# Attention scores of a step issued for four banks together, masks in row groups, part of the row maxima on GpSimd, and a new order

### What is the reference?

```python
q = (x @ Wq + bq)...  # 32 heads of 8
k, v = ...            # 8 heads of 8, each used by 4 query heads
q, k = rope(q), rope(k)
scores = jnp.einsum('bhqd,bhkd->bhqk', q, k_rep) / scale
scores = jnp.where((kpos > qpos)[None, None], -jnp.inf, scores)
attn = jax.nn.softmax(scores, axis=-1)
out = jnp.einsum('bhqk,bhkd->bhqd', attn, v_rep)
return out.transpose(0, 2, 1, 3).reshape(B, T, C) @ Wo + bo
```

### Which lines change?

**Scores.** `st` is now one event per step. TensorE waits until both exponentials of the step before are done, and issues all four scores; `ex` is ScalarE's part, still by pairs, each after its own two scores.

**Masks of the scores.** On a diagonal step 16 matmuls go ahead of the scores. `mask_rows` is the mask's 128 query rows cut into four blocks of 32 and laid down four times, once in each group of 32 partitions. For each block b and each bank gl, 32 rows by 128 columns of mask (stationary) meet a 32-row identity, repeated for the four query heads, and write the block's 32 queries of that bank. They don't wait for `q2`. `mask_rows` lies in the tail of `R1`; VectorE converts it to bfloat16 once, in projection 2, from `rot_a`, filled by four more transfers at the start. `maskb` keeps one mask.

**Maxima.** For tiles 4 to 7 VectorE still takes the larger of two parts, in place. GpSimd does the rest: copy to float16 in column 24, and the rest in column 25. The sign has moved into the keys, whose columns hold -1.0. The low half of the attention output (`f2a`) is GpSimd's as well.

**Order.** `LEAN` has 29 entries in place of 20, up to 13 in size. The planner has new costs, charges `SWITCH` = 0.1 when TensorE changes between scores, values and the rest, and holds `o` in a stream of its own.

```diff
+SWITCH = 0.1
...
-    streams = [[] for _ in range(9)]
+    streams = [[] for _ in range(10)]
...
-                streams[3] += [("st", n, pair, 2 * i + g, g, kt, i) for pair in range(2)]
+                streams[3].append(("st", n, 2 * i + g, g, kt, i))
+                streams[3] += [("ex", n, pair, 2 * i + g, g, kt, i) for pair in range(2)]
...
         if kind == "mx":
-            return [(DVE, 0.8, [])]
+            if ORDER[t // 2] < 4:
+                return [(POOL, 0.8, [("m", *last_m[t])])]
+            return [(DVE, 0.2, [("m", *last_m[t]), ("mx", t - 1)]), (POOL, 0.8, [])]
...
-            diag = e[5] == ORDER[e[6]]
-            return [(PE, 0.65 if diag else 0.22, [("q2", e[3]), ("st", e[1] - 1, e[2])]),
-                    (ACTE, 1.0, [("pvn", e[1] - 2)])]
+            diag = e[4] == ORDER[e[5]]
+            return [(PE, 0.55 if diag else 0.23, [("q2", e[2]), ("ex", t - 1, 0), ("ex", t - 1, 1)])]
+        if kind == "ex":
+            return [(ACTE, 1.0, [("st", t), ("pvn", t - 2)])]
         if kind == "pv":
-            return [(PE, 1.0, [("st", t, 1), ("o", e[2] - 1), ("pj", e[4])])]
+            return [(PE, 0.87, [("ex", t, 1), ("o", e[2] - 1), ("pj", e[4])])]
...
         if kind == "f2a":
-            return [(ACTE, 0.45, [("f1", 2 * t + 1)]), (DVE, 0.45, [])]
+            return [(ACTE, 0.45, [("f1", 2 * t + 1)]), (POOL, 0.75, [])]
...
-            sp.dma_start(maskf, mask_in).then_inc(s_late, 16)
+            sp.dma_start(maskf, mask_in[:, 0, :]).then_inc(s_late, 16)
+            for gl in range(GLO):
+                sp.dma_start(mask_rows_f[ROW * gl:ROW * (gl + 1)],
+                             mask_in[:, 0, :].rearrange("(b q) n -> q b n", q=ROW)).then_inc(s_late, 16)
...
-                    nc.gpsimd.memset(kaug[:, :, :, 24:26], 1.0)
+                    nc.gpsimd.memset(kaug[:, :, :, 24:26], -1.0)
...
+            for kind, p in pool_events:
+                if kind == "mx":
+                    u, t, h = p, ORDER[p // 2], slice(UH * (p % 2), UH * (p % 2 + 1))
+                    m_all = m_part[:, h, 0]
+                    if t >= 4:
+                        wholes += 1
+                        pool.wait_ge(s_whole, wholes)
+                    else:
+                        taken(pool, last_m[u])
+                    nc.gpsimd.tensor_copy(qaug[:, t, h, 24], m_all).then_inc(s_mhi, 1)
+                    highs += 1
+                    pool.wait_ge(s_mhi, highs)
+                    nc.gpsimd.tensor_tensor(qaug[:, t, h, 25], m_all, qaug[:, t, h, 24], ALU.subtract).then_inc(s_m, 1)
+                elif kind == "f2a":
+                    pool.wait_ge(s_ohi, p + 1)
+                    nc.gpsimd.tensor_tensor(o_hl[:, 1], o_tok[:], o_hl[:, 0], ALU.subtract).then_inc(s_olo, 1)
...
+                    if t == 2:
+                        link(nc.vector.tensor_copy(mask_rows, mask_rows_f))
...
-                    link(nc.vector.tensor_scalar(qaug[:, t, h, 24], m_all, -1.0, None, ALU.mult))
-                    nc.vector.scalar_tensor_tensor(out=qaug[:, t, h, 25], in0=m_all, scalar=-1.0,
-                                                   in1=qaug[:, t, h, 24], op0=ALU.mult,
-                                                   op1=ALU.subtract).then_inc(s_m, 1)
+                    nc.vector.tensor_tensor(m_part[:, h, 0], m_part[:, h, 0], m_part[:, h, 1],
+                                            ALU.max).then_inc(s_whole, 1)
...
-                elif kind == "f2a":
-                    dve.wait_ge(s_ohi, t + 1)
-                    nc.vector.tensor_tensor(o_hl[:, 1], o_tok[:], o_hl[:, 0], ALU.subtract).then_inc(s_olo, 1)
...
                     if n >= 1:
-                        pe.wait_ge(s_exp, 2 * (n - 1) + pair + 1)
-                    if kt == 0 and pair == 0:
+                        pe.wait_ge(s_exp, 2 * n)
+                    if diag:
+                        for b in range(GLO):
+                            for gl in range(GLO):
+                                rows, cols = slice(ROW * gl, ROW * (gl + 1)), slice(ROW * b, ROW * (b + 1))
+                                nc.tensor.matmul(
+                                    bank[gl].rearrange("p (j n) -> p j n", j=GQ)[:, :, cols], mask_rows[rows, b, :],
+                                    identb[rows, ROW * gl:ROW * (gl + 1)].unsqueeze(1).to_broadcast([ROW, GQ, ROW]),
+                                    start=b == 0, stop=False, skip_group_check=True)
+                    if kt == 0:
                         taken(pe, ("q2", u))
-                    for gl in (2 * pair, 2 * pair + 1):
+                    for gl in range(GLO):
                         rows = slice(ROW * gl, ROW * (gl + 1))
                         ins = nc.tensor.matmul(bank[gl], kT[rows, gh * GLO + gl, kt * P:(kt + 1) * P],
-                                               qT2[rows, u % 4, :, :], start=True, stop=kt != t)
-                    for gl in (2 * pair, 2 * pair + 1):
-                        if kt == t:
-                            ins = nc.tensor.matmul(bank[gl].rearrange("p (j n) -> p j n", j=GQ), identb[:],
-                                                   maskb[:, 1, :].unsqueeze(1).to_broadcast([P, GQ, P]),
-                                                   start=False, stop=True)
-                    ins.then_inc(s_st, 1)
+                                               qT2[rows, u % 4, :, :], start=not diag, stop=True,
+                                               skip_group_check=True)
+                        if gl % 2:
+                            ins.then_inc(s_st, 1)
```

More of the change, by code:

```diff
@@ L88, in attention_schedule @@
             streams[0].append(("m", k, i, piece))
+            last_m[2 * i + piece[0] // UH] = (k, i, piece)
             k += 1
@@ L106, in attention_schedule @@
                     if last[3] == ORDER[last[4]]:
-                        streams[3].append(("o", last[1]))
+                        streams[9].append(("o", last[1]))
                 last = (n, 2 * i + g, g, kt, i)
@@ L111, in attention_schedule @@
         streams[2] += [("f1", 2 * i + 1), ("f2a", i), ("f2b", i), ("f3", i)]
-    streams[3] += [("pv",) + last, ("o", last[1])]
+    streams[3].append(("pv",) + last)
+    streams[9].append(("o", last[1]))
     streams[4] = [("va", 1), ("sd", 0)] + [("nm", p) for p in range(TT - 1)]
@@ L177, in start @@
         begin = free[engine]
+        if engine == PE and order[PE] and mode.get(e[0], 0) != mode.get(order[PE][-1][0], 0):
+            begin += SWITCH
         if j:
@@ L207, in attention_schedule @@
         if final:
-            done[e] = done[e if e[0] != "st" else e[:3]] = now = begin + cost + 0.15
+            done[e] = done[e[:{"st": 2, "ex": 3}.get(e[0], len(e))]] = now = begin + cost + 0.15
             if e[0] == "pv":
@@ L212, in attention_schedule @@
                     done["last_pv", e[2]] = now
-            if e[0] == "st" and e[2] == 1 and e[5] == ORDER[e[6]]:
+            if e[0] == "ex" and e[2] == 1 and e[5] == ORDER[e[6]]:
                 done["last_st", e[3]] = now
@@ L431, in build @@
         s_m = sem("s_m")
+        s_whole = sem("s_whole")
+        s_mhi = sem("s_mhi")
         s_st = sem("s_st")
@@ L437, in build @@
         s_olo = sem("s_olo")
-        N_CONST, N_LATE = 2 * 16, 2 * 16
+        N_CONST, N_LATE = 2 * 16, (2 + GLO) * 16
         jobs = staging_jobs()
@@ L877, in _ @@
                                          ACT.Copy).then_inc(free_of(e), 1)
-                elif kind == "st":
+                elif kind == "ex":
                     n, pair = e[1], e[2]
```

37 lines of the change are left out of this document (17 added, 20 removed), and 8 rows, old and new, of the table LEAN.

### What does the profiler show before the change?

The page is one execution under the profiler, slowest core; times in us unless marked ns, Lnnn a source line. Parts: engine busy times, 40 slices in busy tenths (PEclk is TensorE's granted clock), DMA queues, the critical chain, the costliest instruction groups (busy, mean ns, idle before and its releaser), DMA issues.

```text
span 680.0 us, 14568 instructions
## 1 busy us (share of the span) xinstructions
PE 574.7 (85%) x4310; PEld 306.2 (45%) x4310; DVE 512.2 (75%) x1521; ACT 405.3 (60%) x830; POOL 244.9 (36%) x201
## 2 busy tenths in 40 slices
PE   3897488999931898999999999999979998999960
PEld 2353355776620343333322323334334655777750
DVE  6689867885749558888898889887747574888864
ACT  5467657765622457775746777677775334666640
POOL 3388416888862000000000000000012773888880
PEclk9899879999875569999999999999988997999995
DMA  5299897876773067462202220222200334999969
GB/s 179 78 302 351 292 291 135 138 143 119 97 124 124 0 209 219 142 190 79 79 1 80 79 78 1 80 80 79 79 1 19 114 128 113 162 148 150 145 70 263
DMA packets 78299, 87.71 MB, mean 129 GB/s; under 512 B 5905, under 2 KB 72337, under 8 KB 78226
## 3 DMA queue, kind: packets, MB, share of 16 engines
q1 hardware_dynamic: 55104, 54.93, 26.5%
q0 software_dynamic: 16608, 21.77, 19.6%
q10 hardware_dynamic: 6514, 10.10, 4.9%
HBM read 33.15 MB, written 53.62 MB: 128 GB/s over the span
## 4 chain that ended last, share of the span: by engine, by line
PE 60%; DVE 13%; issue 7%; ACT 7%; POOL 6%; DMA 5%; SPq 1%; ACTq 0%; DVEq 0%; POOLq 0%
PE psum L1319 16%; PE psum L1564 10%; PE psum L1534 9%; PE psum L1547 5%; POOL xg_dram L697 5%; PE psum L1530 3%; DVE W_ex L1067 3%; PE psum L1551 3%; PE psum L1367 2%; DVE m_part L1270 2%; DMA acc_dram<-R,add_to 2%; DMA R<-acc_dram 2%; ACT W_ex L738 2%; PE psum L1409 1%; PE psum L1410 1%
## 5 line engine op out<-in xcount | busy, mean ns | idle before, releaser
L1270 DVE TENSOR_REDUCE m_part<-psum 128x1 f32<-128x512 f32 (+3 forms) x304 | 182.3, 655 | 33.0 <-PE psum L1534 31.6
L708 POOL DMA_INDIRECT acc_dram<-R,add_to x94 | 148.9, 1584 | 64.7 <-DVE R L1128 43.8
L883 ACT ACTIVATE R<-psum 128x1024 f32<-128x1024 f32 x144 | 141.1, 1022 | 44.0 <-PE psum L1547 33.3
L1319 PE MATMUL psum<-W_ex,R 128*128 x564 | 105.1, 325 | 4.9 <-ACT R L797 4.7
L724 POOL TENSOR_TENSOR R<-R 128x256 f16<-128x256 f32 x6 | 3.9, 667 | 286.7 <-ACT R L865 286.7
L1534 PE MATMUL psum<-kT,qTs 128*128 128x512 f16 (+3 forms) x384 | 99.1, 332 | 1.9 <-DVE m_part L1270 1.2
L697 POOL DMA_INDIRECT xg_dram<-R,o_tok x64 | 73.0, 1141 | 49.0 <-DVE o_tok L1022 30.1
L1564 PE MATMUL psum<-R,vals 128*32 128x512 f32 x576 | 76.7, 604 | 0.4 <-ACT oT L891 0.2
L1319 PE MATMUL psum<-xT,W_sh 128*128 128x512 f16 x264 | 67.3, 409 | 6.0 <-DVE R L1078 3.1
L1319 PEld LDWEIGHTS psum<-W_ex,R 128*128 128x128 f16 x564 | 52.6, 101 | 28.5 <-issue 6.6
L811 ACT ACTIVATE R<-R 128x176 f16<-128x176 f32 x94 | 32.9, 350 | 47.1 <-DVE R L1098 45.9
(11 more groups left out here) (196 smaller groups left out, 1002.4 us busy)
## 6 DMA issues: line engine op xcount, KB each, us to landing
xg_dram<-pad_sb SPq DMA_DIRECT2D x16, 1296.0 KB, 6.6
R<-xg_dram SPq DMA_DIRECT2D x88, 144.0 KB, 3.1
kT<-w_dram ACTq DMA_DIRECT2D x15, 512.0 KB, 5.1
R<-acc_dram SPq DMA_DIRECT2D x24, 256.0 KB, 5.3
acc_dram<-rot_b SPq DMA_DIRECT2D x3, 1152.0 KB, 9.1
acc_dram<-ex SPq DMA_DIRECT2D x6, 576.0 KB, 3.5
xg_dram<-pad_sb SPq DMA_DIRECT2D x17, 144.0 KB
kT<-w_dram SPq DMA_DIRECT2D x4, 384.0 KB, 5.9
```

What stands on the lines that cost most here:

```text
L708: nc.gpsimd.indirect_dma_start(acc_dram[f][n % NA], bass.IndirectOffsetOnAxis(ap=add_to[:, n % 8:n % 8 + 1], axis=0), y_sb[:, n % 4, :], N ...
L883: nc.scalar.activation(prob[:, n % 2, 2 * pair:2 * pair + 2, :].rearrange("p g n -> p (g n)"), psum[:, 1024 * pair:1024 * (pair + 1)], ACT ...
L1270: nc.vector.tensor_reduce(m_part[:, h:h + heads, kt // 4], ps, axis=AX.X, op=ALU.max).then_inc(free_of(e), 1)
L1319: ins = nc.tensor.matmul(o, stat(a, k), mov(b, k), start=first and n == 0, stop=last and n == 3 * k_parts - 1, **kw)
```

### How long did it take before?

| | |
|---|---|
| time, median of 3 runs | 680.17 us (678.83 to 680.18) |
| the profiled execution | 681.94 us, of it the span of the core 680.0 us |
| busy in the span: TensorE matmuls | 574.7 us (85%) |
| VectorE | 512.2 us (75%) |
| ScalarE | 405.3 us (60%) |
| GpSimd | 244.9 us (36%) |
| mean granted TensorE clock | 0.915 of full speed |

### What was predicted before the run?

TensorE's issue bounds attention, VectorE next. -15.7 (TensorE) - 0.5 (VectorE) + 1.5 (GpSimd) + 0.25 (last output tile) = -14.5 us: 667.4 profiled, 665.7 as a median; range 656 to 676.

### What happened to the run time?

Run time went down by 1.3%.

The changed kernel took 671.24 us, the median of 4 runs (667.24 to 672.39), against 679.5 for the kernel before (4 runs, 678.19 to 680.18): a ratio of 0.9873, 95% interval 0.9838 to 0.9907. It is 8.3 us faster; the forecast was 14.5 faster, with a range of 656 to 676. The profiled execution took 672.39, of it a span of 670.4, 9.6 under that of before.

A forecast was written before the change was run, and what follows sets the result against it.

The forecast's parts named there:

- the main term: Attention on TensorE: 17.4 us less to do, paid at nine tenths, 15.7 us faster, four fifths from the masks.
- split or not: Diagonal steps: each of the 16 costs 2 x 0.76 = 1.52 us now, whether its two pairs are apart or adjacent.
- Rival 1: Diagonal steps: small masks run one after another, 1.83 us per step; kernel 3 us slower, 683; chance 0.06.
- It is on the chain for nine tenths of the time: Attention: TensorE's share of the chain that ended last, used to turn 17.4 us saved into 15.7 us.
- I take 0: Joined scores: waiting for both exponentials of the step before costs nothing; the other end was 23.3 us.
- Rival 3: Attention: VectorE or ScalarE's round trip becomes the bound, half the saving shows, about -7, 673; chance 0.15.
- the hand-over: GpSimd's maxima before the transposed queries: 0.1 us of latency for each of 16, 1.5 us slower.
- VectorE's relief: Maxima and attention output: VectorE loses 10.3 us, gains about 0.6; at 4.9% of the chain, 0.5 us faster.
- The bounds of 0.28 and 1.33 us: Maxima on GpSimd: lowest and highest time for a pair of small operations, against 0.43 now.
- the cover I named: Between a unit's last maximum and its transposed queries, other TensorE work hides most of GpSimd's latency.
- rival 2: Scores: 24 formerly split steps each wait a full exponential, 23.3 us; kernel 8.8 us slower, 689; chance 0.05.
- Rival 4: Attention: the new order also closes waits for ScalarE and GpSimd's charge is nil, -23 us, 657; chance 0.17.

The follow-up runs named there:

- the old start: Changed kernel with the joined old order for the first two tiles and the new order after: 665.07 us (6 runs), ratio 0.9822 to the kernel before.

### Why was the prediction right or wrong?

**Right: what bounds, and by which pieces.** TensorE's own time sets the stretch: 188.5 of 199.9 us after, 203.4 of 210.5 before. The measured time lies in the range, and the gain is 8.3 us where I forecast 14.5; the main term was too large, and a loss at the start was missed.

**Right, and undersized: the pieces.** A diagonal step went from 1.52 to 0.55 where I took 0.65, and a joined step saves 0.31 where I took 0.27. My 17.4 us over all of attention should have been 16 x 0.97 + 13 x 0.31 = 19.5, and about 1 more because "split or not" was wrong: side by side, two masked pairs cost 1.6 to 1.7 and not 1.52, in 5 of the 16 steps. Rival 1 is refuted: the masks run beside each other. The overhead per matmul that the Trainium skill states ("TensorEngine Tiling (Array Packing)", Instruction Overhead) would have given 672, which is near the result, but not for that reason: sixteen masks took 0.18 us, less than the estimate of 0.4 for the overhead alone.

**Wrong: "It is on the chain for nine tenths of the time", and with it the waits, "I take 0".** This is the term that was mis-sized. I paid TensorE's whole saving out at one rate, the chain's share, which says what ended last in the run as it was. In the stretch 14.9 us of TensorE's time were saved and 10.6 paid, 71%, and without the new order 6.9, under half. The rate differed by piece: the masks alone paid 77% of their saving in the old order and nine tenths in the new one, so near to the chain's share, while joining the scores paid 2.7 of 8.8 us in the old order. What wasn't paid became waits of TensorE, 7.1 to 11.4 us. Of this growth 1.2 goes to VectorE's reductions and 3.1 to ScalarE's exponentials, if the reductions are made light first. Rival 3 said that half the saving would show because VectorE or ScalarE's round trip becomes the bound; some three tenths didn't show, and nothing turned into a bound. That it is the new wait for both exponentials, and not the joined scores' place in the order, which makes ScalarE's part grow is likely and not shown: no run joined the scores and kept the old waits.

**Wrong in sign: GpSimd's part.** I charged 1.5 us for the hand-over and gave VectorE's relief 0.5. Measured together they are nil in the old order and a gain of 2.3 us in the new one. The bounds of 0.28 and 1.33 us held (0.53), and the cover I named was there.

**Missed: the start.** I said that outside the stretch nothing should move save the clock's steps. The new order also moved the copies of the last three key tiles forward: they begin at 259.6, 262.0 and 263.6 us, in the kernel before at 265.6, 273.0 and 287.4. TensorE waits for them, and its clock falls to half. With the traces paired by when the clock had risen, this start costs 5.5 us if it rose early and 1.3 if it rose late, as it did in the traces of before and after. With the old start the kernel took 665.07 where I forecast 665.7, but that is luck. Its stretch gained 10.7 us and not the 13.5 to 16.5 I had said, and 4.3 came from the first two tiles, where the clock rose 8.5 us earlier, measured from tile 0's first reduction, than in the trace of before. Against the before beside it the gain is 12.1 us by the ratio.

**The waits for both exponentials**, rival 2, are far from its 23.3 us: loads of scores waited 3.3 us more for ScalarE, and halved exponentials give back 1.4 alone and 3.7 behind halved reductions. The loads at the start cost nothing that shows.

**Rival 4** (the new order closes waits) is half true: 3.7 us in the stretch, with loads waiting more and not less for ScalarE. Its sum was off as well: by its own terms, 10.0 us of waits and the charge of 1.5, it is -26 us and 654, under the range, and not -23.

### What carries over to other kernels?

A share of the chain of waits says which engine to relieve, not what the relief pays. Here, with engines that hand a few banks back and forth, at 97% and 86% busy, a piece that only got shorter paid 77 to 90% of what it saved, and one that also changed what TensorE waits for and when it issues paid a third, until the order was made anew. To know what an engine needs by itself, run the kernel with the other engines' pieces halved: it takes two runs and gives the number that sums of pieces missed by 7 to 10 us. Compare a part whose clock can differ between executions only with traces in which it rose at the same point. And when an order is made anew, look at its first microseconds apart from the rest: work pulled forward can leave TensorE waiting there; in these traces one wait of 1.9 us or more came with half clock for the next 7 to 10.

### What did the runs show of the hardware?

Sixteen matmuls of 32 rows and 128 columns, four per row group, delay the four that follow by 0.18 us, and eight, four in each of two row groups, by 0.19: the cost went by the number in one row group, not by the number in all. The first operation of GpSimd on 128x16 took 256 ns and the two-input one 273, VectorE's 203 and 231: at this size the engines differ by a quarter or so, at 128x256 by 1.6 (682 to 418 ns).
